# Third layer: heads moved by direct transfers, the maximum as a row of the operand, four groups of scores abreast

### What does this kernel compute?

```python
def _attention(x, qkv_w, qkv_b, proj_w, proj_b):
    n, t, d = x.shape
    scale = DH ** (-0.5)
    qkv = x @ qkv_w + qkv_b
    qkv = qkv.reshape(n, t, 3, H, DH)
    q, k, v = (qkv[:, :, 0], qkv[:, :, 1], qkv[:, :, 2])
    attn = jnp.einsum('nthd,ntkd->nthk', q * scale, k)
    attn = jax.nn.softmax(attn, axis=-1)
    out = jnp.einsum('nthk,ntkd->nthd', attn, v)
    return out.reshape(n, t, d) @ proj_w + proj_b
```

### What does the change do?

- The trip through device memory goes: SyncE's queue moves each chunk from its stage buffer straight into the tiles, 9 blocks times 4 groups, 36 transfers. The columns of the weights are reordered so that chunks come as queries, keys, values, element by element.
- The negated maximum becomes one more row of the query operand (ones stand in the key operand), stored there by four transfers. The second product, `pick` and `neg_rows` go.
- The scores of one iteration are formed for all four groups in turn, where there were two halves of two groups each; the next scores wait for both exponentials of the iteration before.
- The values are turned with whole tiles of 128 rows in 8 rounds, and behind the maxima.
- TensorE gets 16 pairs of fp32r products, one on rows 0 to 63 and one on rows 64 to 127, whose results are not used, between the last chunk and the wait for queries and keys.

```diff
@@ -140,15 +140,26 @@
 GROUP = 4
 QUARTER = T // GROUP
 GB = QUARTER // TT
-C_LOADS = [(0, 0, NH), (1, 0, NH), (2, 0, 10), (2, 10, NH)]
 SETS = GB // 4
 C_ORDER = [0, 4, 1, 5, 2, 6, 3, 7]
-ROUNDS = 4
-
-
-def c_last(what, h1):
-
-    return (what * NH + h1 - 1) // C_HEADS
+ROUNDS = 8
+WARM_PAIRS = 16
+
+
+def c_chunk_blocks(e):
+
+    out, at_ = [], C_HEADS * e
+    while at_ < min(C_HEADS * (e + 1), 3 * NH):
+        what, h0 = divmod(at_, NH)
+        n = min(NH - h0, C_HEADS * (e + 1) - at_)
+        out.append((what, h0, n, HD * (at_ - C_HEADS * e)))
+        at_ += n
+    return out
+
+
+C_BLOCKS = [c_chunk_blocks(e) for e in range(C_CHUNKS)]
+C_PIECES = [16 * GROUP * sum(b[0] == what for blocks in C_BLOCKS for b in blocks) for what in range(3)]
+NEG_ROW = HD + MASKS
 
 
...
         c_pads_ready = sem("c_pads_ready")
-        c_pick_ready = sem("c_pick_ready")
         c_turned_ready = sem("c_turned_ready")
         c_values_done = sem("c_values_done")
         c_max_ready = sem("c_max_ready")
         c_max_done = sem("c_max_done")
-        c_neg_ready = sem("c_neg_ready")
-        c_neg_done = sem("c_neg_done")
+        c_neg_loaded = sem("c_neg_loaded")
         c_scores_ready = sem("c_scores_ready")
         c_exp_done = sem("c_exp_done")
...
-            sp.dma_start(masks_dram.rearrange("w r t -> r w t"), mask_block[0:MASKS]).then_inc(rows_stored, 16)
+            sp.dma_start(masks_dram.rearrange("w r t -> r w t"), mask_block[0:MASKS + 1]).then_inc(rows_stored, 16)
             sp.wait_ge(rows_stored, 32)
 
             def cross_loads():
 
                 for g in range(GROUP):
-                    rows = slice(TILE_HEADS * g + HD, TILE_HEADS * g + HD + MASKS)
-                    for w, tile in enumerate((c_k, c_q)):
-                        sp.dma_start(tile[rows], masks_dram[w].unsqueeze(1).broadcast_to([MASKS, NH, QUARTER])).then_inc(c_masks_loaded, 16)
+                    for w, tile, n in ((0, c_k, MASKS + 1), (1, c_q, MASKS)):
+                        rows = slice(TILE_HEADS * g + HD, TILE_HEADS * g + HD + n)
+                        sp.dma_start(tile[rows], masks_dram[w, 0:n].unsqueeze(1).broadcast_to([n, NH, QUARTER])).then_inc(c_masks_loaded, 16)
                 for e in range(C_CHUNKS):
                     sp.wait_ge(c_half0_staged, e + 1)
                     sp.wait_ge(c_half1_staged, e + 1)
-                    r0 = C_HEADS * HD * e
-                    sp.dma_start(qkv_dram[r0:r0 + C_ROWS[e]], stage[e][0:C_ROWS[e]]).then_inc(c_stored[e], 16)
-                sp.wait_ge(c_scores_ready, 2 * TT)
+                    for what, h0, n, r0 in C_BLOCKS[e]:
+                        tile = (c_q, c_k, c_v)[what]
+                        for g in range(GROUP):
+                            sp.dma_start(tile[TILE_HEADS * g:TILE_HEADS * g + HD, h0:h0 + n],
+                                         stage[e][r0:r0 + HD * n, g * QUARTER:(g + 1) * QUARTER]).then_inc(c_loaded[what], 16)
+                sp.wait_ge(c_max_done, TT)
+                for g in range(GROUP):
+                    row = c_q[TILE_HEADS * g + NEG_ROW:TILE_HEADS * g + NEG_ROW + 1].rearrange("o h (i b) -> o (h i) b", b=GB)
+                    sp.dma_start(row, cross_neg[:, g * GB:(g + 1) * GB]).then_inc(c_neg_loaded, 16)
+                sp.wait_ge(c_scores_ready, TT)
 
             for l in range(L):
...
             pool.wait_ge(mods_second_ready, 1)
-
-            def cross_loads():
-
-                tiles_, n = (c_v, c_q, c_k), 0
-                source = qkv_dram.rearrange("(h d) n -> d h n", d=HD)
-                for what, h0, h1 in C_LOADS:
-                    while n <= c_last(what, h1):
-                        pool.wait_ge(c_stored[n], 16)
-                        n += 1
-                    for g in range(GROUP):
-                        pool.dma_start(tiles_[what][TILE_HEADS * g:TILE_HEADS * g + HD, h0:h1],
-                                       source[:, what * NH + h0:what * NH + h1, g * QUARTER:(g + 1) * QUARTER]).then_inc(c_loaded[what], 16)
-
-                pool.wait_ge(c_loaded[2], 32 * GROUP)
...
@@ -891,26 +889,23 @@
                     act.wait_ge(c_qkv_ready, e + 1)
                     nc.scalar.copy(stage[e][0:C_ROWS[e], 0:HALF], ps[0:C_ROWS[e], 2 * c_pair(e)]).then_inc(c_half0_staged, 1)
 
+                nc.scalar.activation(c_exp[0:SADA], cT[0:SADA], ACT.Exp, scale=-1.0).then_inc(c_chain, 1)
                 for r in range(ROUNDS):
-                    g0, b0 = 2 * (r // 2), r % 2 * GB // 2
                     act.wait_ge(c_turned_ready, r + 1)
-                    dst = cross_v[:, g0 * GB * VW:(g0 + 2) * GB * VW].rearrange("p (g b c) -> p g b c", g=2, c=VW)[:, :, b0:b0 + GB // 2, 0:HD]
-                    nc.scalar.copy(dst, ps[:, 6:8, 0:GB // 2 * HD].rearrange("p g (b c) -> p g b c", c=HD)).then_inc(c_values_done, 1)
-                for e in range(C_CHUNKS):
-                    act.wait_ge(c_stored[e], 16)
-                nc.scalar.activation(c_exp[0:SADA], cT[0:SADA], ACT.Exp, scale=-1.0).then_inc(c_chain, 1)
-                act.wait_ge(c_neg_ready, 1)
-                nc.scalar.copy(neg_rows[:], ps[:, 0, 0:P]).then_inc(c_neg_done, 1)
+                    dst = cross_v[:, 0:BLOCKS * VW].rearrange("p (g b c) -> p g b c", g=GROUP, c=VW)[:, :, 4 * r:4 * r + 4, 0:HD]
+                    src = ps[:, r].rearrange("p (b g c) -> p g b c", g=GROUP, c=TILE_HEADS)[:, :, :, 0:HD]
+                    nc.scalar.copy(dst, src).then_inc(c_values_done, 1)
+                for what in range(3):
+                    act.wait_ge(c_loaded[what], C_PIECES[what])
 
                 for n in range(TT + 3):
                     if n < TT:
                         for u in (2 * n, 2 * n + 1):
-                            act.wait_ge(c_scores_ready, u + 1)
+                            act.wait_ge(c_scores_ready, n + 1)
                             if n >= 2 and u % 2 == 0:
                                 act.wait_ge(c_pv_done, n - 1)
-                            bank = 2 * (u % 2)
-                            nc.scalar.activation(cross_prob[:, n % 2, 2 * (u % 2):2 * (u % 2) + 2], ps[:, bank:bank + 2], ACT.Exp,
-                                                 scale=ATTN_SCALE).then_inc(c_exp_done, 1)
+                            gs = slice(2 * (u % 2), 2 * (u % 2) + 2)
+                            nc.scalar.activation(cross_prob[:, n % 2, gs], ps[:, gs], ACT.Exp, scale=ATTN_SCALE).then_inc(c_exp_done, 1)
                     if n >= 3:
                         act.wait_ge(c_back_ready, n - 2)
...
@@ -1148,8 +1143,8 @@
 
                         nc.vector.memset(cross_v[:, HD:BLOCKS * VW:VW], 1.0).then_inc(c_pads_ready, 1)
                         nc.vector.memset(cross_v[:, BLOCKS * VW:], 0.0).then_inc(c_pads_ready, 1)
-                for e in (4, 5):
-                    dve.wait_ge(c_stored[e], 16)
+                for what in range(3):
+                    dve.wait_ge(c_loaded[what], C_PIECES[what])
                 nc.vector.memset(heads_n[:], 0.0).then_inc(dve_chain, 1)
                 step()
...
@@ -1467,18 +1462,11 @@
 
                     def turn_values(r):
 
+                        pe.wait_ge(c_max_done, TT - 1 if r < 4 else TT)
                         if r == 0:
-                            pe.wait_ge(c_half0_staged, 1)
-                            pe.wait_ge(c_half1_staged, 1)
-                            pe.wait_ge(c_loaded[0], 16 * GROUP)
-                        else:
-                            pe.wait_ge(c_values_done, r)
-                        b0 = r % 2 * GB // 2
-                        for b in range(b0, b0 + GB // 2):
-                            for g in (2 * (r // 2), 2 * (r // 2) + 1):
-                                rows = slice(TILE_HEADS * g, TILE_HEADS * g + HD)
-                                ins = nc.tensor.transpose(ps[:, 6 + g % 2, (b - b0) * HD:(b - b0 + 1) * HD], block_of(c_v, g, b, HD),
-                                                          ident[rows, rows])
+                            pe.wait_ge(c_loaded[2], C_PIECES[2])
+                        for x in range(4):
+                            ins = nc.tensor.transpose(ps[:, r, x * P:(x + 1) * P], block_of(c_v, 0, 4 * r + x, P), ident[:])
                         ins.then_inc(c_turned_ready, 1)
 
...
@@ -1492,11 +1480,13 @@
                     for e in range(SLOTS, C_CHUNKS):
                         for n in range(2):
                             part(e, n)
-                    for r in range(ROUNDS):
-                        turn_values(r)
+                    for i in range(WARM_PAIRS):
+                        for j, rows in enumerate((slice(0, LOW), slice(LOW, P))):
+                            nc.tensor.matmul(ps[:, 6 + j], hT_hi[rows, i // TT % 2, i % TT * P:(i % TT + 1) * P], hT_hi[rows, i // TT % 2, 0:HALF],
+                                             start=True, stop=True)
                     pe.wait_ge(c_masks_loaded, 32 * GROUP)
-                    pe.wait_ge(c_loaded[1], 16 * GROUP)
```

(67 more changed lines are left out.)

### What did one profiled run look like?

The page is one execution under the profiler, slowest core; times in us unless marked ns, Lnnn a source line. Parts: engine busy times, 40 slices in busy tenths (PEclk is TensorE's granted clock), DMA queues, the critical chain, the costliest instruction groups (busy, mean ns, idle before and its releaser), DMA issues.

```text
span 1094.0 us, 15375 instructions; the slowest of 8 cores (1083.7 to 1094.0 us)
## 1 busy us (share of the span) xinstructions
PE 950.8 (87%) x6162; PEld 546.5 (50%) x6162; DVE 664.6 (61%) x1090; ACT 516.2 (47%) x906; POOL 208.4 (19%) x211
## 2 busy tenths in 40 slices
PE   1867999999879997899999889994699999985977
PEld 1552222222458874122222278883688878862336
DVE  4645899995383765799999084740611474746723
ACT  1422487878632542467877833511032143342653
POOL 2006720000020003750000000003790000004830
PEclk9977999999999997999999999996555799995998
DMA  7264420000320046621000053029210400045400
GB/s 160 63 203 131 134 88 2 1 2 1 82 92 1 1 90 199 177 83 34 1 1 2 1 155 36 1 83 171 81 58 1 119 34 1 14 125 161 112 1 12
DMA packets 33883, 74.20 MB, mean 68 GB/s; under 512 B 5587, under 2 KB 9887, under 8 KB 33812
## 3 DMA queue, kind: packets, MB, share of 16 engines
q1 hardware_dynamic: 28020, 56.01, 19.1%
q0 software_dynamic: 5792, 17.21, 6.8%
HBM read 56.74 MB, written 16.31 MB: 67 GB/s over the span
## 4 chain that ended last, share of the span: by engine, by line
PE 62%; DVE 17%; DMA 11%; SPq 4%; ACT 3%; issue 2%; POOL 1%; DVEq 0%; POOLq 0%; ACTq 0%
PE ps L1408 14%; PE ps L1663 11%; PE ps L1649 10%; DVE maxima L1254 7%; PE ps L1620 6%; DMA k_stack<-parts_scratch 3%; PE ps L1533 3%; PE ps L1759 3%; PE ps L1761 3%; PE ps L1760 3%; PE ps L1394 2%; DMA parts_scratch<-parts 2%; SPq L605 2%; ACT prob L992 2%; PE ps L1547 1%
## 5 line engine op out<-in xcount | busy, mean ns | idle before, releaser
L1254 DVE TENSOR_REDUCE maxima<-ps 128x2 f32<-128x1024 f32 x288 | 340.2, 1221 | 85.5 <-PE ps L1620 85.0
L992 ACT ACTIVATE prob<-ps 128x512 f32<-128x512 f32 x576 | 313.9, 598 | 145.4 <-PE ps L1649 143.6
L1663 PE MATMUL ps<-prob,V 128*32 128x512 f32 (+1 forms) x1280 | 175.7, 568 | 0.5 <-ACT prob L992 0.4
L1649 PE MATMUL ps<-q_stack,k_stack 118*128 118x512 bf16 x512 | 160.5, 386 | 9.2 <-ACT prob L992 6.1
L1620 PE MATMUL ps<-k_stack,q_stack 54*128 54x512 bf16 x608 | 98.2, 394 | 19.9 <-DMA k_stack<-parts_scratch 11.8
L1649 PEld LDWEIGHTS ps<-q_stack,k_stack 118*128 118x128 bf16 x512 | 36.4, 97 | 153.6 <-ACT prob L992 132.5
L1011 ACT ACTIVATE hid<-ps 128x512 f32<-128x512 f32 (+1 forms) x63 | 35.7, 567 | 89.6 <-PE ps L1408 78.1
L1620 PEld LDWEIGHTS ps<-k_stack,q_stack 54*128 54x128 bf16 x608 | 24.6, 94 | 93.4 <-issue 41.5
L1759 PE MATMUL ps<-w_hi,hid_hi 128*128 128x288 f32 x234 | 71.3, 305 | 0.0
L1760 PE MATMUL ps<-w_hi,hid_lo 128*128 128x288 f32 x234 | 69.0, 295 | 0.0
L1761 PE MATMUL ps<-w_lo,hid_hi 128*128 128x288 f32 x234 | 69.0, 295 | 0.0
(11 more groups left out here) (177 smaller groups left out, 1674.3 us busy)
## 6 DMA issues: line engine op xcount, KB each, us to landing
k_stack<-parts_scratch SPq DMA_DIRECT2D x48, 216.0 KB
q_stack<-parts_scratch SPq DMA_DIRECT2D x32, 216.0 KB
ada_tile<-ada_w SPq DMA_DIRECT2D x3, 1944.0 KB
raw<-w_fc POOLq DMA_DIRECT2D x12, 432.0 KB, 4.7
parts_scratch<-parts SPq DMA_DIRECT2D x16, 288.0 KB
raw<-w_fc POOLq DMA_DIRECT2D x12, 384.0 KB, 5.1
raw<-w_qkv SPq DMA_DIRECT2D x8, 432.0 KB, 12.0
heads_scratch<-stage SPq DMA_DIRECT2D x6, 504.0 KB
```

The lines of the kernel that those rows point to most:

```text
L992: nc.scalar.activation(prob[:, turn % 2, k], ps[:, u % 3], ACT.Exp, scale=ATTN_SCALE).then_inc(exp_done, 1)
L1254: nc.vector.reduce_max(dst, ps[:, bank:bank + 2], AX_X).then_inc(aux_free, 1)
L1649: ins = nc.tensor.matmul(ps[:, u % 3, j * width:(j + 1) * width], k_stack[0:SROWS, head, kc * P:(kc + 1) * P], q_of(l, slice(0, SROWS), he ...
L1663: ins = nc.tensor.matmul(ps[TILE_HEADS * j:TILE_HEADS * (j + 1), 7, 0:width], V[:, kc, head * VW:head * VW + TILE_HEADS], prob[:, turn % 2 ...
```

### What were the times without the change?

| what | value |
| --- | --- |
| times of three runs | 1098.94, 1104.4, 1154.34 us |
| span of the profiled execution, slowest core | 1094.0 us |
| spans of the 8 cores | 1083.7 to 1094.0 us |
| TensorE busy | 950.8 us (87%) |
| VectorE, ScalarE, GpSimd busy | 664.6, 516.2, 208.4 us |
| third layer's attention, from the first staged chunk to the last result | about 728 to 862 us |
| granted TensorE clock from 731 to 741 us | 1.00 |
| granted TensorE clock from 750 to 810 us | 0.50 |

### Faster or slower?

The kernel now needs 3.7% less time.

The changed kernel takes 1058.8 us (median of 4 runs, 1056.3 to 1061.7), the kernel before 1098.9 us. One run of the kernel before, at 1154.3 us, was a slow one with a lower granted clock, and every time from here on is the median of the fast runs alone. The ratio is 0.9634, with a 95% interval of 0.9565 to 0.9703, so the changed kernel is faster by 33 to 48 us. The profiled execution has a span of 1054.5 us where it was 1094.0 us.

A forecast was written before the change was run, and what follows sets the result against it. The prediction took a serial chain in the third layer (heads stored and reloaded, maxima, scores) to set the end. Transfers 16, turning -6 and scores 24 sum to 34 us off about 1102: 1068 us, range 1047 to 1084.

The forecast's parts named there:

- Scores: In the second pass: an iteration's scores fall from 5.56 to 2.16 us, 3.4 less, 8 times; 24 us counted as gained.
- The clock stays at 0.54: TensorE's granted clock in the third layer stays 0.54; if added products held it high, up to 20 us more would go.
- The maxima take as long as before: In the third layer, the 21.2 us from the start of the maxima to the first scores stay, set by VectorE.
- The added products cost nothing: Before the maxima: the 32 added products fill an idle TensorE and should end before the keys land, at no cost.
- Transfers: Before the maxima: 36 direct issues take 22 to 30 us from 728.8 us, maxima start near 754 us, 16 us gained.
- The turning of the values behind the maxima: Between maxima and scores: 8 rounds at 1.04 us, about 2 hidden, 6 us lost; the maximum row's transfers run beside them.
- The way to the other side: Rival at the transfers: issues wait 1.7 us each, keys and values land at 790 us, about 1106 us; no separate chance.

### Why was the prediction right in its sum and wrong in some of its reasons?

The main cause of the measured outcome is the order of the score products. The kernel before formed them for two of four groups of tokens at a time, each group in its own 32 partitions; the changed kernel forms them for all four in turn. That alone, put into the kernel before, cut the second pass from 71.4 to 46.0 us and the kernel from 1098.6 to 1069.4 us. Two things are in it. The scores take less: at the same clock of 0.50 sixteen products in a row took 3.11 us alternating over two groups and 2.15 us over four, and 4.08 us where the two halves had other work between them. And TensorE's granted clock changed: over the pass of a core its mean was 0.57 to 0.65 in the two kernels with two groups at a time, though TensorE was hardly ever idle (68.5 of 69 us in the kernel before), and 0.84 to 0.96 in the six with four. With four it was at 1.00 from 5 to 18 us into the pass nearly to its end; with two it rose for some 3.4 us at a time and fell back, until the last 11 us at most.

The Trainium skill, page "TensorEngine Tiling (Array Packing)", section "Tiling Modes", says that different tiles of the array can load weights and multiply in parallel. By that rule four groups overlap more than two, and the runs agree, with 2.15 us for 3.11, though not by a factor of two.

The four forms of the pass make a table, in us. An iteration is a settled one on the slowest core, and its other work is one weighting and two transposes.

| form | whole pass | an iteration | scores in it | other work in it |
| --- | --- | --- | --- | --- |
| two groups, second product | 71.4 | 9.51 | 5.56 | 3.95 |
| two groups, maximum as a row | 59.2 | 8.04 | 4.08 | 3.95 |
| four groups, second product | 46.0 | 4.85 | 2.66 | 2.19 |
| four groups, maximum as a row | 40.4 | 4.22 | 2.03 | 2.19 |

Of the 5.29 us that an iteration lost, 3.53 are scores and 1.76 the clock. Four abreast are worth 25.4 us of the pass with the second product and 18.8 without; the maximum as a row 12.2 us with two groups and 5.6 with four. The second products of an iteration cost 1.48 us with two groups at a time and 0.63 us with four.

Point by point:

- *Scores: 5.56 us an iteration become 2.16, 24 us gained.* The time of the scores held, 2.03 to 2.15 us; the pass gained 31.0 us. The prediction counted the missing second product and the order as one. The runs showed that the order carried 19 to 25 us of it and the missing product 6 to 12.
- *The clock stays at 0.54.* This step failed. It was 0.97 on the slowest core from the third iteration on. At the old clock TensorE would need 2.1 us of scores and 3.95 us of other work, 6.1 us an iteration; it took 4.22. The reason given, that TensorE is half idle at the maxima, misread them: on the slowest core it was busy 12.70 of 13.40 us in the middle of them before and 12.44 of 13.10 after, and the clock was 0.50 all the same. And a low clock at the maxima said nothing on the pass behind them.
- *The maxima take as long as before.* Right: 18.0 us for 18.1.
- *The added products cost nothing.* Right. Left out, the kernel took 1059.5 us instead of 1058.8, with the same pass. They held the clock up 3.6 us longer at the end of the chunks, and it fell to 0.50 for the maxima all the same.
- *Transfers: 36 issues, 22 to 30 us, 16 us gained.* The term was too large. The issues took 29.9 us, 0.82 each, where the 16 us rested on 25; behind them came 3.2 us until the last values had landed and 0.9 us of a memset on VectorE, and neither was in the sum. The gain was 9.6 us (29.4 to 19.8 from the last chunk to the first maximum), and 8.9 us of time when the trip through device memory was put back. TensorE's products for the maxima started early, at 747.2 us, but VectorE waited for the values too, until 758.7 us. That wait, in the diff for all three kinds of heads, had not been priced.
- *The turning of the values behind the maxima: 6 us lost, and the transfers of the maximum row beside it.* The loss was 3.6 us (3.8 to 7.4). The eight rounds took 5.3 us (775.4 to 780.8) and not 8.3, with the clock rising to 1.00 in them. The transfers were not hidden beside them: issued from 777.6 us, they landed at 782.9, and the first scores waited for them. With the row left out and the second product kept, the stretch was 6.1 us.
- *The way to the other side.* Its sum is 1104 us by its own terms, 2 us more than 1102, and not 1106. It did not come: the issues followed each other at 0.82 us and not at 1.7.

So the forecast of 34 us for 37 us of stages is a sum in which errors offset one another, and that is luck: the transfers were put 6 us too high, the turning 2 us too dear, and the pass 7 us too low, mainly for a clock that wasn't foreseen.

What stays open is why the clock rises and stays in the pass with four groups and not with two. TensorE was busy 49.8 of 50 us with two groups, and had a clock of 0.57. Four groups in turn are not enough either: the rounds of the maxima alternate over all four, kept TensorE busy 12.44 of 13.10 us, and ran at 0.50. The Trainium skill, page "TensorE: Matmul & The Clock Gate", section "Part 1: The HAM clock gate", says that "the default state is throttled, and activity releases the throttle". The traces agree on the two levels; they show as well that being busy in the profile isn't enough to tell which of them is granted. No run here varied the number of active rows alone, or the share of the weightings and transposes. That VectorE's wait for the values gives away some 10 us is read from the trace; a kernel without that wait wasn't tried.

### What carries over to other kernels?

Where products use 32 partitions each, write them so that all four groups alternate and stand in one run, before saving on their number: the same 32 products took 2.66 us for 5.56, and an extra product among four groups cost a third of a plain one. After moving a transfer, check what each engine on the next stage waits for, not only the first: here the early keys waited for the values at VectorE. And in a stretch at the lower clock, price the work at both levels: of the 3.8 us an iteration between two and four groups 1.8 were the clock.

### What did the runs show of the hardware?

- Score products with 26 or 27 rows cost nearly the same at both clock levels: sixteen took 2.15 us at 0.50 and 2.03 at 1.00, while 16 weightings of 128 rows went from 1.87 to 1.01 us. Halving the number of groups that alternate costs more (3.11 us) than halving the clock.
- A pass in which TensorE is busy almost without a gap can be near the lower clock over its whole length: 68.5 of 69 us busy at 0.55 in the kernel before. It reached 1.00 for 3.4 us at a time and fell back with TensorE still busy:

```profile
791.00:860.00 69.00, 68.49 (x692) 59.33 (x692) 13.35 (x27) 19.48 (x23) 28.23 (x26) 0.55 0.14 38
815.50:818.90 3.40, 3.40 (x30) 3.07 (x32) 1.21 (x3) 0.87 (x1) 3.25 (x3) 1.00 0.00 0
```

- Products of 26 rows in turn over all four groups, with nothing else among them, ran at the lower clock: in the middle of the maxima TensorE was busy 12.44 of 13.10 us at 0.50.
- Transfers of up to 126 rows of 1 KB each, issued on SyncE's queue out of the stage buffers, follow each other at 0.82 us; 36 of them made 29.9 us.
